# A projection in three fp32r matmuls instead of one float32 matmul, with its low parts made on GpSimd

## The chip, the cores and the metric

One Trainium2 chip, 8 cores, all running the same program on one sequence each; nothing is exchanged between them. The time is the device time in microseconds of the slowest core. TensorE does the matmuls into PSUM, VectorE (DVE in the profile), ScalarE (ACT) and GpSimd (POOL) do elementwise work, SyncE (SP) issues the loads and stores.

## What is computed

Two layers on 512 tokens of 256 numbers per core, each as x = x + layernorm(layer(layernorm(x))). The first is a Mamba-2 block with 4 heads of 128, state 64; the second a mixture of 16 experts (176 wide, 4 per token) with a shared expert of 704. The part that the change touches is the end of the first layer:

```python
yg = y * silu(z)                                  # 512 tokens x 512
var = mean(yg * yg, axis=-1)
attn = (yg * rsqrt(var + 1e-5) * norm_w) @ W_out  # 512 x 256
x = x + layernorm(attn)
h = layernorm(x)                                  # what the experts read
```

Since a layernorm follows, the kernel projects `yg` unscaled, with `norm_w` multiplied into `W_out`, and brings the row's mean square in as a term of the layernorm's epsilon.

## The kernel before

The tokens are worked on in four chunks of 128 (`q` = 0 to 3), in two pairs (`PAIR` = 2). Every engine has its program written out by hand, in one block each; an engine runs its instructions strictly in that order, and semaphores tie the engines together. So the order of the work is the order of the calls in the text, and a wait holds up all that stands behind it on its engine.

**High and low parts.** Most matmuls are done in fp32r with each operand split: a copy to fp32r is the high part, the rest (operand minus high part) the low part. A product is then three matmuls: high by high, high by low, low by high (`three`, L1013 to L1017). For the input projection's weights (`win_hi`, `win_lo`, `high_win` on ScalarE, `split_win` on GpSimd, L348 to L350), the experts' weights (`high_weights` L508 to L515, `low_weights` L375 to L377) and the hidden activations (`hidden_high`, `hidden_low`) this is so. The output projection is an exception: `project_out` (L1164) multiplies `yg` by `w_o` in float32, one matmul for each of the 4 heads, 128x256 out. A float32 matmul stands in the profile as two records.

**The scan.** A chunk goes through `turn_x`, `log_decay`, `scan_inside`, `scan_carried` and `next_state` on TensorE (L1106 to L1162), with `decay` on ScalarE and `scale_x`, `decay_scores`, `decay_b`, `decay_c`, `carry_on` on VectorE. `skip_path(q)` and `gate(q)` (VectorE, L749 to L762) make `yg[q % 2]`: two buffers for four chunks.

**After `yg`.** Three things read it: `squares(q)` on ScalarE (L517, `ysq`), from which GpSimd's `squares(q)` (L379 to L389) makes two additions, 128x256 and 128x128, and TensorE's `sum_squares(q)` (L1181) one column; and `project_out(q)`. Then, per pair, `out_stats(i)` on VectorE (L764 to L781) takes the statistics of the projections in PSUM and adds the mean square to make `ve1`; `power_1(i)` on GpSimd (L391) raises it to -0.5 (`rs1`); `residual(i)` (L787) makes `x1`; `residual_stats`, `norm_stats`, `power_2` and `normalise(i)` (VectorE and ScalarE) make the normalised chunk, `turn_x2(i)` transposes it on TensorE, and `high_x2`, `low_x2` split it. Only then can `up(s)` for that half begin.

**The order on TensorE around it** (L1199 to L1223): scan of chunks 0 and 1, then `project_out(0)`, `project_out(1)`, then `log_decay_from_start(2)`, `sum_squares` of both, `next_state(1)`, `turn_x(3)`, `scan_inside(2)`, `log_decay(3)` (which waits for `x1_done` of the first pair, because its bank holds projection 1), and so on to `turn_x2(0)` and `scan_inside(3)`. Then come the expert steps `s`: `up(s)` (gate and up matmuls of a chunk of hidden columns), `down(s - 2)`. The shared expert has 6 chunks (`EARLY` = 6) and is done for the first half of the tokens (steps 0 to 5) and then for the second (6 to 11); `after_up` hangs other work behind a step: behind `up(0)` the function `rest_of_scan` (L1303) does `scan_carried(3)`, `project_out(2)`, `project_out(3)` and both `sum_squares`. `route(0)`, `turn_x2(1)` stand behind `up(4)`, `route(1)` ahead of `up(6)`, and `turn_logits` in the middle of `up(6)`. From the logits VectorE finds the four best experts, `comb_t` goes to DRAM and comes back spread over the rows (`spread`), and the routed steps, 22 chunks for all tokens, need it.

**GpSimd's order** (L402 to L427): the low parts of the input weights, then the four `masks` (`seg_hi`, `seg_lo`, 8 instructions, behind VectorE's `a_lo`), `rw_lo`, `skip(0)`, `skip(1)`, the multiplication of `norm_w` into `w_o` (L409), `skip(2)`, `skip(3)`, `squares(0)`, `squares(1)`, `power_1(0)`, `low_weights(0)`, `power_2(0)`, `low_weights(1)`, `low_weights(2)`, `squares(2)`, `squares(3)`, `low_weights(3)`, `power_1(1)`, `low_weights(4)`, `power_2(1)`, `low_weights(5)`, and then the rest of the low weights. While GpSimd is idle ahead of the masks, VectorE does the taps of the convolution (L670) and the small instructions that lead to `a_lo`: `dt_neg` (L680), `dt_nabs` (L682), `dt` (L686), `a_dt`, `a_hi`, `a_lo`; ScalarE's exponent and logarithm, `conv_start` and the SiLU of `bc_act` (L482) stand behind `dt_nabs`.

Of the kernel before, what the change touches and what calls it, by code (L numbers as in the profile page):

```python
# [14 lines left out]
P = 128  # L15
# [3 lines left out]
PAIR = QS // 2  # L19
GATES = EXPERTS + 2  # L20
# [71 lines left out]
def sandwich_kernel(nc, x, w_in, w_out, small_d, gates_w, moe_w, ident_d, causal_d, later_d, index_d, out):  # L92
# [44 lines left out]
    with whole:  # L137
# [22 lines left out]
        w_o = alloc("w_o", [P, HEADS, D_MODEL])  # L160
        rw_raw = alloc("rw_raw", [P, KD, GATES])
# [30 lines left out]
        yg = [alloc(f"yg{i}", [P, HEADS, P]) for i in range(2)]  # L192
        ysq = [alloc(f"ysq{i}", [P, HEADS, P]) for i in range(2)]
# [85 lines left out]
        with nc.Block() as block:  # L279
            @block.sync  # L280
            def _(sp):
# [47 lines left out]
                for q in (0, 1, 3, 2):  # L329
                    sp.wait_ge(sem(f"final_done{q}"), 1)  # L330
                    sp.dma_start(out[tokens(q), :], final[:, q, :]).then_inc(sem("out_stored"), 16)
# [3 lines left out]
            def _(pool):  # L335
# [42 lines left out]

                def squares(q):  # L379
# [21 lines left out]

                for q in range(QS):  # L402
                    masks(q)
                pool.wait_ge(sem("rw_hi_done"), 1)
# [3 lines left out]
                pool.wait_ge(sem("wo_loaded"), 16)  # L408
                nc.gpsimd.tensor_tensor(w_o[:], w_o[:], over(norm_col, D_MODEL), ALU.mult).then_inc(sem("w_o_done"), 1)  # L409
                skip(2)  # L410
                skip(3)
                squares(0)
# [5 lines left out]
                low_weights(2)  # L418
                squares(2)
                squares(3)  # L420
# [12 lines left out]
            def _(act):  # L433
# [83 lines left out]
                def squares(q):  # L517

                    act.wait_ge(sem("yg_done"), q + 1)
                    if q >= 2:  # L520
                        act.wait_ge(sem("sq_pair_done"), q - 1)
# [74 lines left out]
                high_weights(3)  # L596
                silu_gate(0)
                squares(2)
# [19 lines left out]
                for q in (0, 1, 3, 2):  # L618
                    act.wait_ge(sem("shiftf_done"), q // PAIR + 1)
                    nc.scalar.activation(centred_out[:, q, :], out_cols(q), ACT.Identity, bias=shiftf[:, q:q + 1]).then_inc(sem(f"centred_out_done{q}"), 1)  # L620

            @block.vector
            def _(dve):
# [131 lines left out]
                def gate(q):  # L755
                    dve.wait_ge(sem("y_sum_done"), q + 1)
                    if q >= 2:

                        dve.wait_ge(sem("ysq_done"), q - 1)
                        dve.wait_ge(sem("projected"), q - 1)  # L760
# [187 lines left out]
                gate(3)  # L948
                out_stats(1)
                hidden(1)  # L950
                residual(1)
                hidden_low(1)
                residual_stats(1)
                hidden(2)
                norm_stats(1)
                hidden_low(2)
# [49 lines left out]
                for q in (0, 1, 3, 2):  # L1006
                    dve.wait_ge(sem("rsf_done"), q // PAIR + 1)
                    dve.wait_ge(sem(f"centred_out_done{q}"), 1)
# [376 lines left out]
```

## Time and profile before

| | us |
|---|---|
| median of 3 runs | 188.15 (186.2 to 188.42) |
| the profiled execution | 187.71 |
| its span, core 6, the slowest | 185.9 |
| spans of the eight cores | 180.7 to 185.9 |
| VectorE, ScalarE, GpSimd busy | 110.4, 87.0, 82.8 |
| granted TensorE clock, mean of a core | 0.966 to 0.991 |
| load of `w_o`, issue to landing | 9.2 |

The span goes from a core's first to its last instruction; the device time has 1.8 us around it. Times in the rows are from the start of the span. PE is TensorE's matmuls, PEld its weight loads. Records of one engine overlap a little, since a matmul's record holds its way through the array too; the distance of two starts tells what one costs. In a timeline, "idle before <- releaser" is how long the engine stood still ahead of the instruction and what ended that.

### The profile page before, as it was taken

What the parts mean: (1) busy time and instruction counts of PE and PEld (TensorE: products, weight loads), DVE (VectorE), ACT (ScalarE), POOL (GpSimd) and SP (SyncE); (2) the same over time, 40 slices, a digit from 0 to 9 for tenths busy, and PEclk for the clock granted to TensorE, in tenths of its full rate; (3) what the DMA queues carried; (4) which work ended last, traced back from release to release, by engine and by line L of the source; (5) the groups of instructions that cost most, each with busy time, mean ns of one, the idle gap of its engine ahead of it and who ended that gap; (6) DMA issues with size and microseconds to landing.
All of it is one profiled execution on the core that took longest, in us unless ns stands there. A gap on an engine that the chain in (4) does not pass through costs nothing.

```text
span 185.9 us, 2865 instructions; the slowest of 8 cores (180.7 to 185.9 us)
## 1 busy us (share of the span) xinstructions
PE 171.9 (92%) x1018; PEld 147.2 (79%) x1018; DVE 110.4 (59%) x246; ACT 87.0 (47%) x153; POOL 82.8 (45%) x73
## 2 busy tenths in 40 slices
PE   5459999998999999999799999999999999999980
PEld 4346878887789999998588888888888888888870
DVE  1578886968775757832557754555545544455564
ACT  3142869962662454372264645444455444442231
POOL 2347199955838600065056454443333344440011
PEclk9957999999999999999889999999999999999997
DMA  5860720000340430009936577554555655210003
GB/s 119 205 209 0 254 56 0 5 0 0 97 134 9 162 88 0 5 21 100 301 115 218 161 194 198 166 147 141 144 150 164 141 177 203 72 56 5 0 0 113
DMA packets 11359, 20.14 MB, mean 108 GB/s; under 512 B 1856, under 2 KB 4544, under 8 KB 11344
## 3 DMA queue, kind: packets, MB, share of 16 engines
q1 hardware_dynamic: 10912, 19.80, 38.9%
q10 hardware_dynamic: 432, 0.15, 0.4%
q8 instruction: 8, 0.13, 0.3%
q14 instruction: 7, 0.06, 0.1%
HBM read 19.12 MB, written 0.56 MB: 106 GB/s over the span
## 4 chain that ended last, share of the span: by engine, by line
PE 76%; DVE 8%; DMA 8%; issue 2%; ACT 2%; POOL 1%; POOLq 1%; DVEq 0%; SPq 0%
PE bank L1015 16%; PE bank L1016 15%; PE bank L1017 15%; PE bank L1267 6%; PE bank L1269 6%; PE bank L1268 6%; DMA spread<-comb_scratch 4%; PE bank L1178 4%; DMA x_in<-in_x 3%; PE bank L1118 2%; DVE bank L930 1%; DVE x_norm L640 1%; PE bank L1133 1%; PE bank L1161 1%; DVE seg_lo L942 1%
## 5 line engine op out<-in xcount | busy, mean ns | idle before, releaser
L377 POOL TENSOR_TENSOR w_lo<-win_raw,w_hi 128x768 fp32r<-128x768 f32 x15 | 27.7, 1849 | 35.5 <-ACT w_hi L515 34.9
L576 ACT ACTIVATE seg_hi<-bank 128x512 fp32r<-128x512 f32 (+2 forms) x34 | 17.8, 523 | 48.7 <-DVE bank L930 48.6
L377 POOL TENSOR_TENSOR win_lo<-win_raw,win_hi 128x768 fp32r<-128x768 f32 (+1 forms) x13 | 23.5, 1807 | 27.3 <-ACT win_hi L515 26.7
L927 DVE TENSOR_TENSOR weighted<-bank,spread 128x512 f32<-128x512 f32 x22 | 15.2, 692 | 27.8 <-ACT bank L566 23.0
L1015 PE MATMUL bank<-xt_hi,win_hi 128*128 128x512 f32 (+2 forms) x82 | 31.0, 378 | 0.1
L942 DVE TENSOR_TENSOR seg_lo<-bank,seg_hi 128x512 fp32r<-128x512 f32 (+2 forms) x34 | 20.3, 597 | 18.2 <-ACT seg_hi L576 17.9
L1016 PE MATMUL bank<-xt_lo,win_hi 128*128 128x512 f32 (+2 forms) x82 | 30.4, 370 | 0.0
L1017 PE MATMUL bank<-xt_hi,win_lo 128*128 128x512 f32 (+2 forms) x82 | 30.1, 368 | 0.0
L1015 PE MATMUL bank<-xt_hi,w_hi 128*128 128x512 f32 (+1 forms) x72 | 26.8, 372 | 1.7 <-DVE bank L930 1.3
L1016 PE MATMUL bank<-xt_lo,w_hi 128*128 128x512 f32 (+1 forms) x72 | 26.4, 367 | 0.0
L1017 PE MATMUL bank<-xt_hi,w_lo 128*128 128x512 f32 (+1 forms) x72 | 26.2, 364 | 0.0
L930 DVE TENSOR_TENSOR bank<-weighted,bank 128x512 f32<-128x512 f32 (+2 forms) x34 | 20.4, 601 | 6.3 <-PE bank L1017 3.6
L566 ACT ACTIVATE bank<-bank 128x512 f32<-128x512 f32 x22 | 12.8, 583 | 12.6 <-PE bank L1017 12.6
L1017 PEld LDWEIGHTS bank<-xt_hi,win_lo 128*128 128x128 f32 (+1 forms) x82 | 15.8, 193 | 3.0 <-issue 0.3
L1015 PEld LDWEIGHTS bank<-xt_hi,win_hi 128*128 128x128 f32 (+1 forms) x82 | 15.8, 193 | 2.9 <-DVE xt_lo L644 0.4
L1016 PEld LDWEIGHTS bank<-xt_lo,win_hi 128*128 128x128 f32 (+1 forms) x82 | 15.8, 193 | 2.1 <-issue 0.2
L1015 PEld LDWEIGHTS bank<-xt_hi,w_hi 128*128 128x128 f32 x72 | 13.9, 193 | 4.0 <-issue 2.0
L1267 PE MATMUL bank<-w_hi,seg_hi 128*128 128x256 f32 x60 | 16.9, 282 | 0.0
L1268 PE MATMUL bank<-w_lo,seg_hi 128*128 128x256 f32 x60 | 16.9, 282 | 0.0
L1269 PE MATMUL bank<-w_hi,seg_lo 128*128 128x256 f32 x60 | 16.9, 282 | 0.0
L1017 PEld LDWEIGHTS bank<-xt_hi,w_lo 128*128 128x128 f32 x72 | 14.0, 194 | 2.2
L1016 PEld LDWEIGHTS bank<-xt_lo,w_hi 128*128 128x128 f32 x72 | 14.0, 195 | 1.8
(169 smaller groups left out, 334.2 us busy)
## 6 DMA issues: line engine op xcount, KB each, us to landing
win_raw<-in_moe SPq DMA_DIRECT2D x27, 384.0 KB, 3.8
spread<-comb_scratch SPq DMA_DIRECT2D x8, 256.0 KB, 4.2
spread<-comb_scratch SPq DMA_DIRECT2D x4, 224.0 KB, 4.0
spread<-comb_scratch SPq DMA_DIRECT2D x4, 192.0 KB, 4.3
spread<-comb_scratch SPq DMA_DIRECT2D x4, 160.0 KB, 3.8
x_in<-in_x SPq DMA_DIRECT2D x2, 256.0 KB, 4.4
win_raw<-in_W_in SPq DMA_DIRECT2D x2, 256.0 KB, 7.5
win_raw<-in_W_in SPq DMA_DIRECT2D x1, 512.0 KB, 9.1
```

What stands on the lines that cost most here:

```text
L377: nc.gpsimd.tensor_tensor(w_lo[slot_of(c)][:, w_cols(c)], raw[c % RAW_SLOTS][:, w_cols(c)], f32(w_hi[slot_of(c)][:, w_cols(c)]), ALU.subtr ...
L566: nc.scalar.activation(p_g[b][:], p_g[b][:], ACT.Silu).then_inc(sem("silu_g_done"), 1)
L576: nc.scalar.activation(h_hi[s % H_SLOTS][rows, cols], hidden_bank(s)[rows, cols], ACT.Copy).then_inc(sem("h_hi_done"), 1)
L927: nc.vector.tensor_tensor(weighted[b][:], p_g[b][:], spread[r % SPREAD_SLOTS][:], ALU.mult).then_inc(sem("weighted_done"), 1)
L930: nc.vector.tensor_tensor(hidden_bank(s)[rows, cols], weighted[b][rows, cols], hidden_bank(s)[rows, cols], ALU.mult).then_inc(sem("hidden_ ...
L942: nc.vector.tensor_tensor(h_lo[s % H_SLOTS][rows, cols], hidden_bank(s)[rows, cols], f32(h_hi[s % H_SLOTS][rows, cols]), ALU.subtract).the ...
L1015: nc.tensor.matmul(dst, lh, rh, start=start, stop=False)
L1016: nc.tensor.matmul(dst, lh, rl, start=False, stop=False)
L1017: return nc.tensor.matmul(dst, ll, rh, start=False, stop=stop)
L1267: nc.tensor.matmul(dst, hh[:, tokens(q)], hi, start=(s == (0, EARLY)[q // PAIR] and q % PAIR == 0), stop=False, skip_group_check=True)
L1268: nc.tensor.matmul(dst, hh[:, tokens(q)], lo, start=False, stop=False, skip_group_check=True)
L1269: last = nc.tensor.matmul(dst, hl[:, tokens(q)], hi, start=False, stop=(s in (EARLY - 1, FIRST_ROUTED - 1, len(STEPS) - 1)), skip_group_ch ...
```

## The change

The projection is done as the other products are, by three fp32r matmuls for each head. For that `w_o_hi` and `w_o_lo` are made once, and `yg_hi`, `yg_lo` for each chunk: the high part on ScalarE ahead of its square, the low part on GpSimd (`low_y`). `gate(q)` waits for `yg_lo_done` where it waited for `projected`; ScalarE and GpSimd wait for `projected` before they reuse their buffers. On GpSimd the multiplication into `w_o` and the high part move ahead of the masks, the low part of `w_o` behind them, and `low_y(0)`, `low_y(1)` stand ahead of `squares(0)`. ScalarE's `squares(2)` moves ahead of `silu_gate(0)`. VectorE does `hidden(1)`, `hidden_low(1)` ahead of `out_stats(1)`. On TensorE `next_state(1)` moves ahead of `project_out(0)` and `turn_x(3)` between the two projections; of the second pair, `project_out(3)` and both `sum_squares` move behind `up(1)`. The last stores keep their order (0, 1, 3, 2), under one semaphore in place of four.

```diff
+                def low_y(q):
+                    pool.wait_ge(sem("yg_hi_done"), q + 1)
+                    if q >= 2:
+                        pool.wait_ge(sem("projected"), q - 1)
+                    nc.gpsimd.tensor_tensor(yg_lo[q % 2][:], yg[q % 2][:], f32(yg_hi[q % 2][:]), ALU.subtract).then_inc(sem("yg_lo_done"), 1)
...
+                pool.wait_ge(sem("wo_loaded"), 16)
+                nc.gpsimd.tensor_tensor(w_o[:], w_o[:], over(norm_col, D_MODEL), ALU.mult).then_inc(sem("w_o_scaled"), 1)
+                pool.wait_ge(sem("w_o_scaled"), 1)
+                nc.gpsimd.tensor_copy(w_o_hi[:], w_o[:]).then_inc(sem("w_o_hi_done"), 1)
                 for q in range(QS):
                     masks(q)
+                pool.wait_ge(sem("w_o_hi_done"), 1)
+                nc.gpsimd.tensor_tensor(w_o_lo[:], w_o[:], f32(w_o_hi[:]), ALU.subtract).then_inc(sem("w_o_done"), 1)
...
                 skip(1)
-                pool.wait_ge(sem("wo_loaded"), 16)
-                nc.gpsimd.tensor_tensor(w_o[:], w_o[:], over(norm_col, D_MODEL), ALU.mult).then_inc(sem("w_o_done"), 1)
                 skip(2)
                 skip(3)
+                low_y(0)
+                low_y(1)
                 squares(0)
                 squares(1)
...
+                low_y(2)
                 squares(2)
+                low_y(3)
                 squares(3)
...
                     act.wait_ge(sem("yg_done"), q + 1)
+                    if q >= 2:
+                        act.wait_ge(sem("projected"), q - 1)
+                    nc.scalar.activation(yg_hi[q % 2][:], yg[q % 2][:], ACT.Copy).then_inc(sem("yg_hi_done"), 1)
...
                 high_weights(3)
+                squares(2)
                 silu_gate(0)
-                squares(2)
                 hidden_high(0)
...
                         dve.wait_ge(sem("ysq_done"), q - 1)
-                        dve.wait_ge(sem("projected"), q - 1)
+                        dve.wait_ge(sem("yg_lo_done"), q - 1)
...
                 gate(3)
+                hidden(1)
+                hidden_low(1)
                 out_stats(1)
-                hidden(1)
+                hidden(2)
                 residual(1)
-                hidden_low(1)
+                hidden_low(2)
                 residual_stats(1)
-                hidden(2)
                 norm_stats(1)
-                hidden_low(2)
...
                 def project_out(q):
-                    pe.wait_ge(sem("yg_done"), q + 1)
+                    pe.wait_ge(sem("yg_lo_done"), q + 1)
...
+                    hi, lo = yg_hi[q % 2], yg_lo[q % 2]
                     for h in range(HEADS):
-                        last = nc.tensor.matmul(p_v[q], yg[q % 2][:, h, :], w_o[:, h, :], start=(h == 0), stop=(h == HEADS - 1), skip_group_check=True)
+                        nc.tensor.matmul(p_v[q], hi[:, h, :], w_o_hi[:, h, :], start=(h == 0), stop=False, skip_group_check=True)
+                        nc.tensor.matmul(p_v[q], hi[:, h, :], w_o_lo[:, h, :], start=False, stop=False, skip_group_check=True)
+                        last = nc.tensor.matmul(p_v[q], lo[:, h, :], w_o_hi[:, h, :], start=False, stop=(h == HEADS - 1), skip_group_check=True)
...
-                for q in range(PAIR):
-                    project_out(q)
+                next_state(1)
+                project_out(0)
+                turn_x(3)
+                project_out(1)
                 log_decay_from_start(2)
                 for q in range(PAIR):
                     sum_squares(q)
-                next_state(1)
-                turn_x(3)
                 scan_inside(2)
...
                 def rest_of_scan():
                     scan_carried(QS - 1)
-                    for q in range(PAIR, QS):
-                        project_out(q)
+                    project_out(PAIR)
+
+                def last_projection():
+                    project_out(QS - 1)
                     for q in range(PAIR, QS):
                         sum_squares(q)
 
-                after_up = {0: rest_of_scan, EARLY + 2: lambda: mark(0), FIRST_ROUTED: lambda: mark(1)}
+                after_up = {0: rest_of_scan, 1: last_projection, EARLY + 2: lambda: mark(0), FIRST_ROUTED: lambda: mark(1)}
```

## Rows read from the trace of the kernel before

**Rows 1.** The page's first part: busy time, share of the span, instructions

```profile
PE 171.9 (92%) x1018; PEld 147.2 (79%) x1018; DVE 110.4 (59%) x246; ACT 87.0 (47%) x153; POOL 82.8 (45%) x73
```

**Rows 2.** The chain that ended last, in order of time: start, duration, what

```profile
38.25 3.65 PE bank L1178 x16
...
44.38 0.79 DVE x L791 x2
...
45.30 0.47 PE bank L1060
...
53.72 3.73 PE bank L1178 x16
```

**Rows 3.** Busy time by stretch: us; PE, PEld, DVE, ACT, POOL; clock; DMA

```profile
57.65:72.00 14.35, 14.35 (x122) 13.80 (x122) 9.19 (x30) 6.71 (x19) 5.99 (x5) 1.00 0.29 84
```

**Rows 4.** Timeline of TensorE: start, duration, engine, line, what

```profile
60.55 0.28 PE L1267 MATMUL bank<-w_hi,seg_hi 128*128 128x256 f32 x1
...
61.27 0.28 PE L1015 MATMUL bank<-xt_hi,win_hi 128*128 128x256 f32 x1
...
91.24 0.69 PE L1015 MATMUL bank<-xt_hi,w_hi 128*128 128x512 f32 x1 [1.31 <-DVE bank L930]
```

**Rows 5.** Timeline of ScalarE

```profile
23.41 0.62 ACT L482 ACTIVATE bc_act<-conv 128x512 f32<-128x512 f32 x1
...
37.50 0.61 ACT L522 ACTIVATE ysq<-yg 128x512 f32<-128x512 f32 x1
```

**Rows 6.** Timeline of GpSimd

```profile
0.74 0.53 POOL L336 MEMSET seg_hi<- 128x512 f32 x1 [0.29 <-POOLq L1376]
...
13.65 1.27 POOL L350 TENSOR_TENSOR win_lo<-win_raw,win_hi 128x512 fp32r<-128x512 f32 x1 [2.55 <-ACT win_hi L444]
15.56 2.39 POOL L350 TENSOR_TENSOR win_lo<-win_raw,win_hi 128x1024 fp32r<-128x1024 f32 x1 [0.63 <-DVE win_hi L648]
22.66 1.04 POOL L367 TENSOR_TENSOR seg_hi<-causal,a_hi 128x512 fp32r<-128x512 f32 x1 [4.71 <-DVE a_lo L693]
...
32.88 1.90 POOL L409 TENSOR_TENSOR w_o<-w_o,small 128x1024 f32<-128x1024 f32 x1
...
38.19 0.73 POOL L384 TENSOR_TENSOR sq_pair<-ysq 128x256 f32<-128x256 f32 x1 [1.41 <-ACT ysq L522]
38.99 0.46 POOL L389 TENSOR_TENSOR sq_sum<-sq_pair 128x128 f32<-128x128 f32 x1
...
43.27 0.70 POOL L393 TENSOR_TENSOR rs<-ve,power 128x2 f32<-128x2 f32 x1 [1.54 <-DVE ve L781]
...
57.30 1.84 POOL L377 TENSOR_TENSOR win_lo<-win_raw,win_hi 128x768 fp32r<-128x768 f32 x1
```

**Rows 7.** Timeline of VectorE

```profile
13.70 1.78 DVE L648 CAST win_hi<-win_raw 128x1024 fp32r<-128x1024 f32 x1
...
19.47 0.17 DVE L682 TENSOR_TENSOR dt_nabs<-dt_y,dt_neg 128x16 f32<-128x16 f32 x1
...
39.02 0.69 DVE L762 TENSOR_TENSOR yg<-bank,gate_z 128x512 f32<-128x512 f32 x1
...
43.02 0.16 DVE L781 SCALAR_TENSOR_TENSOR ve<-sse,mv 128x2 f32<-128x2 f32 x1
...
51.93 0.68 DVE L762 TENSOR_TENSOR yg<-bank,gate_z 128x512 f32<-128x512 f32 x1
...
58.46 0.69 DVE L781 SCALAR_TENSOR_TENSOR ve<-sse,mv 128x2 f32<-128x2 f32 x1
...
68.31 0.42 DVE L942 TENSOR_TENSOR seg_lo<-bank,seg_hi 128x256 fp32r<-128x256 f32 x1 [0.45 <-ACT seg_hi L576]
```

**Rows 8.** DMA issues: count, KB each, median us from issue to landing

```profile
c_act<-bc_act SPq DMA_DIRECT2D x2, 128.0 KB, 2.3
```

**Rows 9.** Busy time by stretch, columns as in rows 3, behind TensorE's pause

```profile
88.00:97.00 9.00, 7.69 (x35) 6.13 (x34) 4.95 (x8) 3.51 (x6) 2.01 (x2) 0.81 0.66 201
```

**Rows 10.** Timeline of TensorE on core 4, behind its pause

```profile
95.04 0.47 PE L1015 MATMUL bank<-xt_hi,win_hi 128*128 128x512 f32 x1 [1.49 <-DVE bank L930]
```

More of the change, by code:

```diff
@@ L19 @@
 PAIR = QS // 2
+LAST_ORDER = (0, 1, 3, 2)
 GATES = EXPERTS + 2
@@ L160, in sandwich_kernel @@
         w_o = alloc("w_o", [P, HEADS, D_MODEL])
+        w_o_hi = alloc("w_o_hi", [P, HEADS, D_MODEL], F32R)
+        w_o_lo = alloc("w_o_lo", [P, HEADS, D_MODEL], F32R)
         rw_raw = alloc("rw_raw", [P, KD, GATES])
@@ L192, in sandwich_kernel @@
         yg = [alloc(f"yg{i}", [P, HEADS, P]) for i in range(2)]
+        yg_hi = [alloc(f"yg_hi{i}", [P, HEADS, P], F32R) for i in range(2)]
+        yg_lo = [alloc(f"yg_lo{i}", [P, HEADS, P], F32R) for i in range(2)]
         ysq = [alloc(f"ysq{i}", [P, HEADS, P]) for i in range(2)]
@@ L328, in _ @@
                         load_raw(W_SLOTS + RAW_SLOTS + r)
-                for q in (0, 1, 3, 2):
-                    sp.wait_ge(sem(f"final_done{q}"), 1)
+                for q in LAST_ORDER:
+                    sp.wait_ge(sem("final_done"), LAST_ORDER.index(q) + 1)
                     sp.dma_start(out[tokens(q), :], final[:, q, :]).then_inc(sem("out_stored"), 16)
@@ L616, in _ @@
                         turn_comb()
-                for q in (0, 1, 3, 2):
+                for q in LAST_ORDER:
                     act.wait_ge(sem("shiftf_done"), q // PAIR + 1)
-                    nc.scalar.activation(centred_out[:, q, :], out_cols(q), ACT.Identity, bias=shiftf[:, q:q + 1]).then_inc(sem(f"centred_out_done{q}"), 1)
+                    nc.scalar.activation(centred_out[:, q, :], out_cols(q), ACT.Identity, bias=shiftf[:, q:q + 1]).then_inc(sem("centred_out_done"), 1)
             @block.vector
@@ L1005, in _ @@
                 dve.wait_ge(sem("settled"), QS)
-                for q in (0, 1, 3, 2):
+                for q in LAST_ORDER:
                     dve.wait_ge(sem("rsf_done"), q // PAIR + 1)
-                    dve.wait_ge(sem(f"centred_out_done{q}"), 1)
-                    nc.vector.scalar_tensor_tensor(final[:, q, :], centred_out[:, q, :], rsf[:, q:q + 1], x1[:, q, :], ALU.mult, ALU.add).then_inc(sem(f"final_done{q}"), 1)
+                    dve.wait_ge(sem("centred_out_done"), LAST_ORDER.index(q) + 1)
+                    nc.vector.scalar_tensor_tensor(final[:, q, :], centred_out[:, q, :], rsf[:, q:q + 1], x1[:, q, :], ALU.mult, ALU.add).then_inc(sem("final_done"), 1)
             @block.tensor
```

## The prediction

> **What bounds the kernel now.** I read the page first: TensorE is busy for 171.9 of 185.9 us [rows 1]. So most of the span is TensorE's own work, and what matters is whether it pauses. I then read the chain that ended last through the stage of the change. From 38.25 to 45 us it goes through both projections, VectorE's residual (44.38) and then `log_decay(3)`, which had to wait for `x1_done` (45.30); at 53.72 the chain is in projections 2 and 3 [rows 2]. From 57.65 to 72.00 TensorE is busy for 14.35 of 14.35 us [rows 3]. In that stretch it has no slack to give: a pause inserted before it moves everything behind it. The one pause after it, 1.31 us ahead of 91.24 [rows 4], ends with the table of expert weights coming back from DRAM. The chain to that table begins at `turn_logits`, inside TensorE's order, so it moves with TensorE and the pause stays.
>
> **Part 1, the matmuls.** The float32 projection takes 3.65 us for two chunks, eight matmuls [rows 2], so 0.456 us each and 1.83 us a chunk. The new one does 12 fp32r matmuls of 128x256 a chunk. Six such matmuls of `down` start at 60.55 and the next group starts at 61.27 [rows 4]: 0.12 us each, 1.44 us a chunk. TensorE saves 0.39 us a chunk, 1.6 us in all. That is the whole gain.
>
> **Part 2, the low part on the first pair.** Before a projection there is now a copy on ScalarE, about 0.62 us (the square of the same tile takes 0.61 at 37.50 [rows 5]), and then a subtraction on GpSimd: 128x512 took 1.27 us [rows 6]. With the handovers of about 0.08 us that is 2.0 us that did not exist. Chunk 0: ScalarE is free for it at 37.50, `yg_hi` is there at 38.12, the low part at 39.5, and TensorE starts the projection at 39.6 in place of 38.25. `next_state(1)`, 0.6 us, now fills the start of that wait; 0.7 us stay idle. The projection ends at 41.05, `turn_x(3)` at 41.65. Chunk 1: `yg` is done at 39.71 [rows 7], `yg_hi` at 40.4, the low part at 41.75, so the projection runs from 41.8 to 43.3, where it ended at 41.9.
>
> The squares are later still. On GpSimd they stand behind both `low_y`: the pair of additions took 0.73 us and 0.46 us, from 38.19 on [rows 6], 1.27 with the handover. Two of them from 41.75 end at 44.3, and `sum_squares(1)` at 44.6. `ve` ran at 43.02 [rows 7] and will run at 44.95: 1.9 us late. `rs1` came at 43.97 [rows 6], 0.4 before the residual used it at 44.38 [rows 2], since the state update and the carried decay stood ahead on VectorE. They still do; they take 0.93 us, in which GpSimd makes `rs1` (0.7). So the residual starts at about 46.0 instead of 44.3: **+1.65 us**. `log_decay(3)` waits for it (it was already the wait at 45.30), and everything up to `up(0)` moves by that. Bounds: if GpSimd's low part cost only what the 256-wide addition does (0.73 us) it would be +0.6; if both squares and low parts run a tenth slower, +2.0.
>
> **Part 3, the second pair.** I count in the old times, with the shift added at the end. `yg` of chunk 2 is done at 52.61 [rows 7]; `yg_hi` 53.27, low part 54.65, projection 54.75 to 56.25 where TensorE would have begun at 53.72 [rows 2]: idle 1.05. ScalarE now squares chunk 2 ahead of `silu_gate(0)`, so that gate comes only at 53.75, and with it `hidden(0)`, `hidden_low(0)` and, behind them on VectorE, `skip_path(3)` and `gate(3)`: `yg` of chunk 3 at 56.8, some 1.5 us later than now. Its copy ends at 57.45 and its low part at 58.85. TensorE has done `up(1)` by 57.7 and waits 1.2 us. Projection 3 then ends at 60.4, the squares (GpSimd until 60.1) let `sum_squares` end at 60.7, and `up(2)` ends at about 62.15 where it ended at 60.55 [rows 4]: +1.6 (idle 1.05 + 1.2 + 0.1, less the two savings of 0.39). Behind that, GpSimd does `low_weights(3)`, 1.84 us [rows 6], between the late squares and `power_1(1)`; so `rs1` comes at 62.7, the residual ends at 63.65 and the normalised chunk starts at 66.2: later than TensorE's +1.6 allows. ScalarE's `normalise(1)` holds `silu_gate(3)` behind it; I follow it to `hidden_low(4)` at about 70.5 to 70.95 (68.31 to 68.73 before [rows 7], with TensorE taking it up at 68.79), so `down(4)` is 2.1 us late. **+2.1 us**, bounds +1.0 (the pauses filled except the first) and +2.8.
>
> **Part 4, the weights.** GpSimd's 4.71 us of idle time ahead of the masks (22.66) receives the multiplication, 1.90 us, and the copy to `w_o_hi` [rows 6]. No row has a GpSimd copy of 128x1024. Above it is bounded by the two-input subtraction, 2.39 us, below by twice the memset of 128x512 (0.53), so 1.05 [rows 6]. I take 1.1, because a copy reads one input as the memset reads none, where the subtraction reads two. Both fit into the idle time, and the masks would not move by themselves. `w_o_lo`, 2.39 us, takes the place of the multiplication (1.90) in the queue: GpSimd is free 0.5 us later, at 37.3, still ahead of `low_y(0)`. The weights' load is issued ahead of all this (9.2 us to landing), so nothing waits for it.
>
> But VectorE has small instructions in just that stretch. The `ve` of 128x2, with both inputs in SBUF, took 0.16 us at 43.02 with GpSimd idle, and 0.69 at 58.46 [rows 7]: it ended at 59.15, and the GpSimd subtraction that ran since 57.30 ended at 59.14 [rows 6]. The SBUF-to-SBUF cast of `win_hi` began at 13.70, 0.05 us behind a GpSimd subtraction of 1.27 us, and took 1.78 [rows 7]. So such instructions end only when GpSimd's does. `dt_neg` and `dt_nabs` (19.47 [rows 7]) are of both kinds. `dt_neg` will wait for the multiplication's end at 19.8; the copy starts then, and `dt_nabs` ends with it, at 21.1 instead of 19.64. ScalarE's exponent, the next `conv_start`, the table load and `bc_act` (23.41 [rows 5]) follow, 1.0 us late, after a short wait for TensorE there is used up. `bc_act` then ends at 25.05, and TensorE wants it at 24.7; the copy of its half lands 2.3 us after it [rows 8], at 27.4, and TensorE would want that at 26.7: **+0.75 us**. Bounds: 0 if the two slip between GpSimd's instructions, +2.05 if the copy takes 2.39.
>
> The Trainium skill (SBUF — State Buffer, Who interferes with whom) says that GpSimd and VectorE's second port pair hold an exclusive lock for a whole instruction, and that the later one blocks fully. The trace agrees, with 0.69 against 0.16 us. By that rule Part 4 costs its 0.75 us; by durations added up alone it would cost nothing, and the sum would be 191.4.
>
> The Trainium skill (GPSIMD Engine Reference, When to use GPSIMD) calls one-input work there roughly line rate; at its 1.2 GHz that is an estimate of 0.85 us for the copy, and the sum would be 0.2 us less.
>
> **Sum.** 0.75 + 1.65 + 2.1 = 4.5 us on the profiled execution's 187.71, of which 185.9 is the span: 192.2 us. That execution lies 0.4 below the median of the runs shown. The names of the semaphores at the end of the kernel change nothing: the same waits in the same order.
>
> **Rivals.**
> *The pauses vanish (other side).* If TensorE's own work sets the end at every step, the moved `next_state`, `turn_x(3)` and `up(1)` cover the hops, and the 1.6 us saved show: 186.1. For it: 92% busy. Against it: chunk 0's hop takes 2.0 us from 37.50 and its cover ends at 38.85; it decides at a hop of 1.35 us or less, which a 1.27 us subtraction alone nearly uses up.
> *Only the first pair pays.* The second pair's delays meet slack that I don't see, such as `up(1)` and `hidden` being reordered well: 187.7 + 1.65 + 0.2, about 189.6.
> *No collision in Part 4*, 191.4. For it: the small instructions may fall into GpSimd's gaps. Against it: the collision is the same on all cores, since both sides shift with the input's arrival.
> *The clock falls.* At 91.24, after 1.31 us of idleness, the first matmul takes 0.69 us [rows 4], and over 88 to 97 us the granted clock is 0.81 [rows 9], a part of them at 1.2 and the rest at 2.4 GHz: 9 us less a fifth, about 1.7 us lost. On core 4 a matmul behind a pause of 1.49 us takes 0.47 [rows 10], and the clock there stays full. The change adds pauses of 0.7 to 1.3 us in front of dense work. One more such fall gives 193.8.
>
> **How the numbers follow.** Forecast as summed (190.5 to 194) 0.42; no collision 0.20; clock fall on top 0.13; only the first pair 0.15; pauses vanish 0.10. Two per cent of 188.15 is 3.8 us, about what a measurement of this kernel can tell from no change; it lies at 191.9. Slower by more than that: 0.32 of the first, 0.05 of the second, all 0.13 of the third, 0.50. Faster: 0.05, from the last two. The rest, 0.45, is within. The range goes from 188.0 (half of the first-pair case's distance left out) to 196.5 (copy at 2.39, 193.5, with a clock fall and the upper bounds of Part 3).
>
> **What would show it.** Right: the projection as 12 matmuls 0.12 us apart; TensorE idle behind `low_y` in front of projections 0, 2 and 3, with 0.7, 1.0 and 1.2 us; `ve` some 1.9 us later against the second `yg`; `dt_nabs` over 1 us long; `up(2)` later against `up(0)` by 1.6. Wrong: projections with no idle time in front, `log_decay(3)` as early after `yg` as now, `dt_nabs` at 0.17 us, or `hidden_low(4)` no later than `up(2)`.

## The result, and the profile after

The changed kernel takes 192.9 us (median of 4 runs, 192.31 to 193.63) where the kernel before took 187.43 beside it (186.2 to 188.42): a ratio of 1.034, with an interval of 1.030 to 1.039. Slower by 5.5 us. The profiled execution took 192.83; its slowest core is again core 6, with a span of 191.0 us (186.5 to 191.0 over the eight). In some executions the cores of one die show a lower clock than the others and the time is longer; the ratios leave these out and the medians do not, so the two can differ a little. The kernel before was measured again beside the experiments, with a median of 186.45 us (kernels 1 to 3 and 5), 186.65 (6 to 9) and 186.62 (4 and 10).

The page of the changed kernel, first part (columns as in [rows 1]) and the line of the granted clock in 40 slices of the span, tenths of full speed:

```profile
PE 172.7 (90%) x1034; PEld 148.5 (78%) x1034; DVE 111.7 (58%) x246; ACT 88.7 (46%) x157; POOL 91.1 (48%) x79
...
PEclk9859999999669999999999999999999999999998
```

The line of the clock in the kernel before:

```profile
PEclk9957999999999999999889999999999999999997
```

TensorE's busy time has hardly changed, although its matmuls became cheaper: the clock shows two slices at 0.6, about 48 to 57 us into the span, where the kernel before has 0.9 (the low figures at the start stand in both). The rest of the 5.1 us of span is idle time of TensorE. Its timeline on core 6 shows where (columns as in [rows 4]):

```profile
18.00 0.41 PE L1105 MATMUL bank<-ident,dt_rows 4*128 4x4 f32 x4
...
31.28 0.60 PE L1135 MATMUL bank<-ident,conv 128*128 128x128 f32 x4
...
39.89 0.39 PE L1201 MATMUL bank<-w_o_hi,yg_hi 128*128 128x256 f32 x1 [0.68 <-POOL yg_lo L388]
40.11 0.28 PE L1202 MATMUL bank<-w_o_lo,yg_hi 128*128 128x256 f32 x1
40.23 0.28 PE L1203 MATMUL bank<-w_o_hi,yg_lo 128*128 128x256 f32 x1
...
47.57 0.48 PE L1082 MATMUL bank<-seg_hi,later_r 128*128 128x512 f32 x1 [1.39 <-DVE x L813]
...
54.44 0.55 PE L1037 MATMUL bank<-xt_hi,w_hi 128*128 128x256 f32 x1
...
58.48 0.39 PE L1201 MATMUL bank<-w_o_hi,yg_hi 128*128 128x256 f32 x1 [0.20 <-POOL yg_lo L388]
...
62.59 0.39 PE L1201 MATMUL bank<-w_o_hi,yg_hi 128*128 128x256 f32 x1 [1.03 <-POOL yg_lo L388]
...
65.98 0.28 PE L1292 MATMUL bank<-w_hi,seg_hi 128*128 128x256 f32 x1
...
76.20 0.42 PE L1310 MATMUL bank<-ident,logit_rows 18*128 18x18 f32 x4
```

Three of the four projections begin on `yg_lo`, GpSimd's low part, and `log_decay(3)` (47.57) waits 1.39 us for `x`, the residual of the first pair. The same marks in the kernel before, as far as they do not stand ahead already (`log_decay(3)` was at 45.30 [rows 2], the first `down` at 60.55 [rows 4]):

```profile
18.61 0.41 PE L1083 MATMUL bank<-ident,dt_rows 4*128 4x4 f32 x4
...
31.07 0.60 PE L1113 MATMUL bank<-ident,conv 128*128 128x128 f32 x4
...
45.30 0.47 PE L1060 MATMUL bank<-seg_hi,later_r 128*128 128x512 f32 x1 [0.51 <-DVE x L791]
...
50.65 0.36 PE L1015 MATMUL bank<-xt_hi,w_hi 128*128 128x256 f32 x1 [0.39 <-DVE xt_lo L823]
...
70.41 0.42 PE L1285 MATMUL bank<-ident,logit_rows 18*128 18x18 f32 x4
```

The distances of these starts, in us. Core 3 is the one core of the changed kernel whose clock was full through all five stretches; in the kernel before all cores agree within 0.07 in each of them.

| stretch | before | after, core 3 | after, core 6 | predicted change |
|---|---|---|---|---|
| turning `dt_rows` to `turn_x(0)` | 12.46 | 12.46 | 13.28 | +0.75 |
| to `log_decay(3)` | 14.23 | 16.13 | 16.29 | +1.65 |
| to `up(0)` | 5.35 | 5.34 | 6.87 | 0 |
| to the first `down` | 9.90 | 11.53 | 11.54 | +1.6 |
| to `turn_logits` | 9.86 | 10.23 | 10.22 | +0.5 |
| sum | 51.80 | 55.69 | 58.20 | +4.5 |

So +3.9 us of waits on a core with a full clock, and +6.4 on core 6. What comes behind gives 0.8 back there, since VectorE had the table of expert weights sooner after `turn_logits` (18.43 us for 19.26), and 0.6 was gained before the first row. The third row is the surprise. No wait was added to it; the windows behind the 1.4 us pause, core 6 and then core 3 (columns as in [rows 3]), show why:

```profile
49.00:56.00 7.00, 7.00 (x35) 6.15 (x36) 4.21 (x12) 3.59 (x5) 4.17 (x3) 0.52 0.52 152
```

```profile
49.00:56.00 7.00, 5.73 (x44) 4.56 (x43) 4.79 (x12) 5.02 (x8) 4.80 (x3) 1.00 0.46 139
```

Granted clock 0.52: in nearly the whole window TensorE ran at 1.2 GHz on core 6, and it does 35 matmuls in 7.00 us of busy time where core 3 does 44 in 5.73 at 2.4 GHz. Seven of eight cores fell so, with 6.64 to 8.25 us in the third row.

The timelines of GpSimd and of VectorE on core 6, from the stretch ahead of the scan and from the first pair:

```profile
17.70 1.89 POOL L414 TENSOR_TENSOR w_o<-w_o,small 128x1024 f32<-128x1024 f32 x1
19.65 1.04 POOL L416 CAST w_o_hi<-w_o 128x1024 fp32r<-128x1024 f32 x1
...
38.56 1.27 POOL L388 TENSOR_TENSOR yg_lo<-yg,yg_hi 128x512 fp32r<-128x512 f32 x1 [0.25 <-ACT yg_hi L541]
40.82 1.28 POOL L388 TENSOR_TENSOR yg_lo<-yg,yg_hi 128x512 fp32r<-128x512 f32 x1 [0.99 <-ACT yg_hi L541]
42.06 0.74 POOL L395 TENSOR_TENSOR sq_pair<-ysq 128x256 f32<-128x256 f32 x1
```

```profile
18.65 0.97 DVE L702 TENSOR_SCALAR dt_neg<-dt_y 128x16 f32<-128x16 f32 x1
19.65 1.06 DVE L704 TENSOR_TENSOR dt_nabs<-dt_y,dt_neg 128x16 f32<-128x16 f32 x1
...
39.38 0.69 DVE L784 TENSOR_TENSOR yg<-bank,gate_z 128x512 f32<-128x512 f32 x1
...
45.49 0.16 DVE L803 SCALAR_TENSOR_TENSOR ve<-sse,mv 128x2 f32<-128x2 f32 x1
...
74.11 0.42 DVE L964 TENSOR_TENSOR seg_lo<-bank,seg_hi 128x256 fp32r<-128x256 f32 x1 [0.45 <-ACT seg_hi L598]
```

`dt_neg` ends with GpSimd's multiplication and `dt_nabs` with its copy, as Part 4 forecast. But only core 6 shows the second: `dt_neg` is 0.27 to 1.18 us long on all eight, `dt_nabs` 1.06 on core 6 and 0.17 or 0.18 on the other seven, whose first row of the table is 12.46 to 12.63. On cores 2, 3, 5 and 7 the copy had begun ahead of `dt_neg`, and it was `dt_neg` that ended with it. On cores 0, 1 and 4 the copy and `dt_nabs` start in the same hundredth of a microsecond, as on core 6, and yet `dt_nabs` is short. Core 0, VectorE and then GpSimd:

```profile
18.16 0.18 DVE L704 TENSOR_TENSOR dt_nabs<-dt_y,dt_neg 128x16 f32<-128x16 f32 x1
```

```profile
18.16 1.09 POOL L416 CAST w_o_hi<-w_o 128x1024 fp32r<-128x1024 f32 x1
```

### The profile page after: what moved, and what is told of

It is laid out like the page before. It is cut to its first block, busy times and chain, and to the rows that moved or that the text cites. A ratio compares the mean times of both kernels' runs of the same rounds, so it can differ in the third digit from the quotient of the medians.

```text
span 191.0 us, 2909 instructions; the slowest of 8 cores (186.5 to 191.0 us)
## 1 busy us (share of the span) xinstructions
PE 172.7 (90%) x1034; PEld 148.5 (78%) x1034; DVE 111.7 (58%) x246; ACT 88.7 (46%) x157; POOL 91.1 (48%) x79
## 4 chain that ended last, share of the span: by engine, by line
PE 57%; POOL 11%; DMA 10%; issue 7%; DVE 7%; ACT 4%; SPq 1%; POOLq 1%; DVEq 0%; ACTq 0%
PE bank L1037 12%; PE bank L1038 12%; PE bank L1039 12%; PE bank L1292 5%; PE bank L1293 5%; PE bank L1294 5%; DMA win_raw<-in_moe 5%; POOL w_lo L382 3%; DMA x_in<-in_x 3%; POOL win_lo L382 2%; POOL sq_pair L395 2%; DMA c_act<-bc_act 1%; POOL yg_lo L388 1%; DVE bank L952 1%; DVE x_norm L662 1%
```

## The experiments

The theory after this reading: the low part's way through ScalarE and GpSimd (the hop, below) and the changed order each add waits, and the longer pause ahead of `log_decay(3)` costs the clock on top. The rivals: that the collision with VectorE's small instructions (Part 4) carries a good part, that the order is free, and that the slow clock is of another origin than the pause.

Several experiments use the same filler: 10 matmuls of 128x256 whose result nobody reads, placed where TensorE stands idle. The clock at a place is read on all eight cores of each profiled execution.

**1. The weights alone.** The kernel before, with the split weights made on GpSimd as in the change; the projection stays in float32 and does not read them.

```diff
+                pool.wait_ge(sem("wo_loaded"), 16)
+                nc.gpsimd.tensor_tensor(w_o[:], w_o[:], over(norm_col, D_MODEL), ALU.mult).then_inc(sem("w_o_scaled"), 1)
+                pool.wait_ge(sem("w_o_scaled"), 1)
+                nc.gpsimd.tensor_copy(w_o_hi[:], w_o[:]).then_inc(sem("w_o_hi_done"), 1)
                 for q in range(QS):
                     masks(q)
+                pool.wait_ge(sem("w_o_hi_done"), 1)
+                nc.gpsimd.tensor_tensor(w_o_lo[:], w_o[:], f32(w_o_hi[:]), ALU.subtract).then_inc(sem("w_o_done"), 1)
```

> The kernel before, with nothing but the changed preparation of the output weights (w_o_hi and w_o_lo are made but not used; the projection stays in float32). Theory (GpSimd and VectorE's small instructions exclude each other, and who comes first decides): dt_neg is 0.3 to 1.2 us long on every core; where it ends after GpSimd's copy has started, dt_nabs is about 1 us long and TensorE reaches turn_x(0) about 0.8 us later (13.3 us behind the turning of dt_rows in place of 12.5), on the other cores 12.5 as before. Time 0 to +0.9 us against before, so a ratio of 1.000 to 1.005. Rival (the idle time hides it all): dt_neg and dt_nabs 0.17 us on every core, ratio 1.000.

186.42 us beside 186.45, ratio 0.999 (0.996 to 1.003). `dt_nabs` is long on core 1 (first row of the table 13.18) and on core 3 (12.50), and 0.17 elsewhere. Core 1, VectorE and then GpSimd:

```profile
18.31 1.06 DVE L688 TENSOR_TENSOR dt_nabs<-dt_y,dt_neg 128x16 f32<-128x16 f32 x1
```

```profile
18.31 1.04 POOL L407 CAST w_o_hi<-w_o 128x1024 fp32r<-128x1024 f32 x1
```

Both start in the same hundredth of a microsecond, as on core 6 above, and then the small one waits out the copy. On cores 0, 2, 4, 5 and 7 they start together too, and there `dt_nabs` takes 0.17 or 0.18 us and the copy 1.08 for 1.04. So it is a race behind the multiplication's end, lost on 1 core of 8 after and 2 of 8 here. The changed kernel and kernels 1, 3 and 5 to 8 all prepare the weights like this: `dt_nabs` took 0.89 to 1.06 us on 11 of their 56 cores, and the first row of the table was above 12.75 on three (13.28, 13.18 and 12.91). Part 4 costs a core that loses up to 0.8 us, and the kernel's median nothing.

**2. The order alone.** The changed kernel with the float32 projection of before: no `yg_hi`, `yg_lo`, `w_o_hi`, `w_o_lo`, the multiplication into `w_o` back behind `skip(1)`, and all the new orders.

```diff
-                        nc.tensor.matmul(p_v[q], hi[:, h, :], w_o_hi[:, h, :], start=(h == 0), stop=False, skip_group_check=True)
-                        nc.tensor.matmul(p_v[q], hi[:, h, :], w_o_lo[:, h, :], start=False, stop=False, skip_group_check=True)
-                        last = nc.tensor.matmul(p_v[q], lo[:, h, :], w_o_hi[:, h, :], start=False, stop=(h == HEADS - 1), skip_group_check=True)
+                        last = nc.tensor.matmul(p_v[q], yg[q % 2][:, h, :], w_o[:, h, :], start=(h == 0), stop=(h == HEADS - 1), skip_group_check=True)
```

> The changed kernel with the projection back in float32: no high and low parts of yg or w_o, the multiplication into w_o back at its old place; all changed orders of TensorE, ScalarE and VectorE stay. Theory (the low parts' hop costs, the order is nearly free): turn_x(0) to log_decay(3) 14.2 to 14.9 us (14.2 before, 16.1 after), first up to first down 9.9 to 10.6 (9.9 and 11.5), time +0 to +1.5 us against before. Rival (the order costs by itself, since next_state and turn_x(3) stand in front of the projections and yg of chunk 3 comes late): 15.5 and 11.0 or more, time +3 us or more.

189.69 us, ratio 1.014 (1.008 to 1.021): the order by itself costs 2.7 us by the ratio, 3.2 by the medians. That missed what was expected, 0 to 1.5. On the cores with a full clock `turn_x(0)` to `log_decay(3)` takes 15.05 us for 14.23, and the first `down` to `turn_logits` 10.22 for 9.86: +1.15. The pause ahead of `log_decay(3)`, and the window behind it, core 1:

```profile
44.48 0.48 PE L1065 MATMUL bank<-seg_hi,later_r 128*128 128x512 f32 x1 [1.38 <-DVE x L796]
```

```profile
44.00:54.00 10.00, 9.52 (x48) 8.17 (x49) 6.38 (x19) 4.92 (x8) 5.45 (x5) 0.66 0.35 107
```

`next_state(1)` and `turn_x(3)` used to fill the wait for `x1`. Ahead of and between the projections they delay projection 1, on which `x1` rests, and nothing is left to fill with: the pause is 1.38 us for 0.51, without any low part. Behind it the clock fell on four cores.

**3. The pause filled.** The changed kernel with the filler ahead of `log_decay(3)`.

```diff
                 scan_inside(2)
+                pe.wait_ge(sem("sse_done"), 1)
+                for i in range(10):
+                    nc.tensor.matmul(bank[2][:, 256:512], rows_r[0][:], seg_hi[:, 0, 0:256], start=True, stop=True, skip_group_check=True)
                 log_decay(3)
```

> The changed kernel with ten extra 128x256 fp32r matmuls, 1.2 us, into an unused half of a bank, ahead of log_decay(3), where TensorE stands still for 1.38 us. Their result is not read. Theory (that pause is what drops the clock to 1.2 GHz on seven of eight cores): granted clock 1.00 from 46 to 58 us on all or nearly all cores, log_decay(3) to the first up 5.3 us in place of 6.9 on the slowest; but the first up to the first down stays at 11.5, since the pause ahead of projection 2 is there again. Time 1.3 to 1.7 us below the changed kernel: 191.4, ratio to before 1.021. Rival (the clock falls for another reason, or the pauses altogether): clock 0.5 to 0.8 in that stretch as in the changed kernel, 192.9 or more.

190.8 us, ratio 1.022 (1.017 to 1.027), as expected. TensorE on core 1, and the stretch behind:

```profile
45.25 1.43 PE L1242 MATMUL bank<-seg_hi,rows_r 128*128 128x256 f32 x10
46.87 0.47 PE L1082 MATMUL bank<-seg_hi,later_r 128*128 128x512 f32 x1 [0.19 <-DVE x L813]
```

```profile
50.00:56.00 6.00, 4.84 (x36) 3.90 (x32) 3.80 (x10) 4.15 (x6) 4.17 (x3) 1.00 0.40 118
```

`log_decay(3)` comes no sooner for it, it still waits for `x`, but `log_decay(3)` to `up(0)` is 5.34 to 5.35 us on all eight cores. The useless work makes the kernel 2.1 us faster (192.9 to 190.8; by the two ratios 2.3). That is what the clock behind this pause costs, and it hangs on the pause. One part missed: the clock was expected to be full up to 58 us on nearly all cores, but on cores 2, 3, 4 and 6 it fell behind the next pause, the 0.95 us ahead of projection 2. Core 6:

```profile
55.00:60.00 5.00, 4.08 (x21) 4.08 (x22) 2.15 (x4) 2.89 (x7) 3.30 (x5) 0.66 0.00 1
```

There `up(0)` to the first `down` takes 11.76 to 11.78 us, on the other four 11.53 to 11.55 as in the changed kernel. So that fall costs only 0.2 us, since the slower TensorE has no wait left ahead of projection 3 (1.0 us on the other four), and the 2.1 us are net of it.

**4. The order alone, filled.** Kernel 2 with the filler of kernel 3.

> The order-only kernel (projection in float32, changed orders) with the same ten extra matmuls ahead of log_decay(3); their result is not read. Theory (of the order's 3.2 us only 1.2 are waits and the rest is the clock that falls behind the 1.38 us pause): granted clock 1.00 from 44 to 56 us on all cores, turn_x(0) to turn_logits 40.5 us as in the order-only kernel's cores with a full clock, time 1.1 to 1.6 us above the kernel before, ratio 1.006 to 1.009 in place of 1.0143. Rival (the order costs its 3 us by something else): ratio 1.012 or more.

187.75 us, ratio 1.005 (1.003 to 1.008), at the low end of what was expected. All eight cores show the full-clock distances of kernel 2. So of its 2.7 us by the ratio 1.0 were waits and 1.7 clock. Against kernel 3, which differs from it by the split and the weights' preparation alone, the split costs 3.05 us; by the distances it is 1.08 in the first pair (16.13 less 15.05) and 1.67 in the second (11.53 less 9.86).

**5. The low part on VectorE.** `low_y(q)` there instead of on GpSimd.

```diff
                 gate(0)
+                low_y(0)
                 skip_path(1)
                 gate(1)
                 scale_x(2)
+                low_y(1)
...
                 token_offset(0)
+                low_y(2)
...
                 gate(3)
+                low_y(3)
                 hidden(1)
```

> The changed kernel with low_y on VectorE, behind gate(0), behind scale_x(2), behind token_offset(0) and behind gate(3). Theory (GpSimd's 1.27 us in the hop and the squares queued behind it are what the first pair pays): the low part takes about 0.7 us, the squares are done 2 us earlier, turn_x(0) to log_decay(3) 14.8 to 15.3 in place of 16.1, the pauses ahead of projections 2 and 3 0.4 and 0.4 in place of 0.95 and 1.03, time 2 to 3 us below the changed kernel, about 190.3. Rival (the wait is only exchanged for VectorE's own queue, which is as full there): less than 0.7 us gained.

190.85 us, ratio 1.020 (1.012 to 1.027). It takes 2.0 us off the changed kernel (2.7 by the ratios), but not all of the split's cost. Waits of 0.4 us were expected ahead of projections 2 and 3; on core 5 they are 0.34 and 1.01, so the second missed. In the first pair no projection waits any more; `turn_x(3)` waits 0.26 instead, for `xs`, which `low_y` displaced on VectorE. `turn_x(0)` to `log_decay(3)` takes 15.42, `up(0)` to the first `down` 10.92. The chain of waits on core 5 (engine, what waits, on what; sum, count, longest):

```profile
PE bank L1082 <- DVE x L809: 1.4, 1, 1.4
...
PE bank L1201 <- DVE yg_lo L780: 1.4, 2, 1.0
```

The pause of 1.38 us stays, and the clock fell behind it on 2 cores of 8.

**6. No low part of `yg`.** `low_y` is left out and the third matmul multiplies `yg_hi` by `w_o_hi` once more, so the product lacks the low part of `yg` and counts the high one twice.

```diff
-                    hi, lo = yg_hi[q % 2], yg_lo[q % 2]
+                    hi, lo = yg_hi[q % 2], yg_hi[q % 2]
```

> The changed kernel without the low part of yg: low_y is left out, the third matmul of each head takes the high part again, and the projection waits for ScalarE's copy alone. It leaves out the product of the low part of yg with the weights. Theory (the hop through GpSimd is what the split adds over the order): the waits ahead of projections 0 to 3 fall from 0.67, 0.15, 0.95 and 1.03 us to about 0, 0, 0 and 0.2; turn_x(0) to log_decay(3) 14.9, first up to first down 10.0 or less; but the pause ahead of log_decay(3) stays at 1.38 (the order makes it), and so do clock falls on some of the cores. Time 2 to 3 us under the changed kernel, ratio to before 1.010 to 1.018. Rival (the 12 matmuls or the copy cost more than the float32 ones): ratio above 1.02.

188.92 us, ratio 1.015 (1.010 to 1.020). `turn_x(0)` to `log_decay(3)` takes 14.55 us: with the same matmuls, GpSimd's hop is worth 1.6 us in the first pair (16.13 less 14.55) and 1.1 in the second (11.53 less 10.43). The second is less than expected: projection 3 still waits 0.7 us where 0.2 was expected, and what ends its wait is ScalarE's copy, so its `yg` is late by the new order. The pause of 1.38 us is there too, and the clock fell behind it on 3 of 8.

**7. The first pair in the old order.** The changed kernel with TensorE's order of before in the first pair.

```diff
-                next_state(1)
-                project_out(0)
-                turn_x(3)
-                project_out(1)
+                for q in range(PAIR):
+                    project_out(q)
                 log_decay_from_start(2)
                 for q in range(PAIR):
                     sum_squares(q)
+                next_state(1)
+                turn_x(3)
```

> The changed kernel with TensorE's order of the first pair as before: both projections, log_decay_from_start(2), the squares, next_state(1), turn_x(3). Theory (the moved next_state and turn_x(3) hide nothing that counts, since the residual waits for the squares through GpSimd, and taking them away from behind the squares opens the 1.38 us pause that drops the clock): the waits ahead of projections 0 and 1 grow to 1.3 and 0.7 us, the pause ahead of log_decay(3) shrinks to about 0.5, turn_x(0) to log_decay(3) 16.0 to 16.4 as in the changed kernel, clock 1.00 in 44 to 56 us on most cores. Time 1 to 2 us under the changed kernel. Rival (the moved work did hide 0.6 to 1.2 us of the hop): 17 us in that stretch, time as the changed kernel or above.

191.48 us, ratio 1.026 (1.022 to 1.030), as expected. TensorE on core 1:

```profile
38.20 0.38 PE L1201 MATMUL bank<-w_o_hi,yg_hi 128*128 128x256 f32 x1 [1.26 <-POOL yg_lo L388]
40.47 0.39 PE L1201 MATMUL bank<-w_o_hi,yg_hi 128*128 128x256 f32 x1 [0.59 <-POOL yg_lo L388]
...
46.09 0.47 PE L1082 MATMUL bank<-seg_hi,later_r 128*128 128x512 f32 x1 [0.52 <-DVE x L813]
```

The two waits for the low part are now open, 1.85 us together, yet `log_decay(3)` is only 0.2 us later than with the moves (16.32 against 16.13), and its pause is 0.52 again, with 5.35 us to `up(0)` on all eight cores. The moved calls hid waits at one place and opened one at another; the kernel is 1.4 us faster without them. It is not free of the clock, though. On cores 3, 4 and 6 the clock fell behind the pause of 1.26 us ahead of projection 0 (`turn_x(0)` to `log_decay(3)` is 16.55 to 16.66 us there), and on cores 0, 1, 3, 4 and 5 behind the 0.95 us ahead of projection 2. The first of the two on core 4:

```profile
37.00:43.00 6.00, 4.74 (x25) 4.40 (x25) 3.01 (x5) 4.26 (x8) 4.24 (x6) 0.72 0.00 0
```

**8. The second pair in the old order.** The changed kernel with the second pair's order of before on TensorE, ScalarE and VectorE.

```diff
-                    project_out(PAIR)
-
-                def last_projection():
-                    project_out(QS - 1)
+                    for q in range(PAIR, QS):
+                        project_out(q)
                     for q in range(PAIR, QS):
                         sum_squares(q)
```

> The changed kernel with the second pair's order as before on all engines: project_out(3) and the squares right behind project_out(2), ScalarE's squares(2) behind silu_gate(0), VectorE's out_stats(1) ahead of hidden(1). Theory (up(1) between the projections covers 1.2 us of the hop of chunk 3; but squares(2) ahead of the gate delays yg of chunk 3 by about 1.5 us, so the moves give little in sum): the wait ahead of projection 2 0.95, ahead of projection 3 about 1.1, first up to first down 11.0 to 11.8 in place of 11.53. Time within 0.6 us of the changed kernel. Rival (the reordering of the second pair is what costs): first up to first down under 10.7.

193.22 us, ratio 1.035 (1.031 to 1.039), within 0.6 us of the changed kernel, as expected. Projections 2 and 3 wait 0.96 and 1.55 us; `up(0)` to `turn_logits` takes 21.94 us for 21.76 in the changed kernel. The moves of the second pair gain 0.2.

**9. The split in the second pair alone, and late.** First pair in float32 and in the old order; projection 2 behind `up(1)`, projection 3 behind `up(2)` and `down(0)`, ScalarE's order of before, `w_o_hi` on GpSimd behind `skip(3)` and `w_o_lo` behind `low_weights(2)`.

```diff
-                after_up = {0: rest_of_scan, 1: last_projection,
+                after_up = {0: rest_of_scan, 1: lambda: project_out(PAIR), 2: last_projection,
```

> A version that tries to keep the saved matmul time and hide the hop: first pair in float32 and in the old order, as before; second pair in three fp32r matmuls, projection 2 behind up(1) and projection 3 behind up(2) and down(0); ScalarE's old order, VectorE's new one; w_o_hi made behind skip(3) and w_o_lo behind low_weights(2), both in idle time of GpSimd. Theory (only an unhidden hop costs): no wait ahead of projections 2 and 3, turn_x(0) to log_decay(3) 14.2 and full clock as before, first up to first down without projection 3 8.2 us, and first up to turn_logits 19.0 in place of 19.76 before. Time 0.3 to 0.8 us under the kernel before, ratio 0.996 to 0.998. Rival (the later x1 of the second pair delays turn_x2(1) by more than that): first up to turn_logits over 20, ratio above 1.002.

188.05 us, ratio 1.008 (1.005 to 1.010). That missed: 0.3 to 0.8 us under the kernel before were expected. No projection waits any more, but `up(0)` to `turn_logits` takes 21.37 us for 19.76. TensorE on core 5:

```profile
61.25 0.38 PE L1034 MATMUL bank<-xt_hi,win_hi 128*128 128x256 f32 x1 [0.74 <-POOL win_lo L382]
...
63.98 0.38 PE L1034 MATMUL bank<-xt_hi,win_hi 128*128 128x256 f32 x1 [0.35 <-POOL win_lo L382]
```

It waits for the experts' low weights instead, `low_weights` on GpSimd, which now stand behind `w_o_lo`, `low_y` and the squares, and ahead of 70.16 another 0.40 us for VectorE's `seg_lo`. So the split's cost has moved from one place in the queues to the next. That no other place in this stretch would do was not tried.

**10. The pause of the kernel before, filled.** The kernel before has a pause of 1.3 us ahead of the routed steps, with a clock of 0.81 behind it on core 6 [rows 4, 9]. The filler goes in there. Its matmuls start sums in a bank in which `mark(0)` has set marks, and so change the output columns held there.

```diff
+                    if s == FIRST_ROUTED + 2:
+                        pe.wait_ge(sem("shared_gated"), 1)
+                        for i in range(10):
+                            nc.tensor.matmul(bank[0][:, 256:512], rows_r[0][:], xt_hi[:, 0, 0:D_MODEL], start=True, stop=True, skip_group_check=True)
                     up(s, amid_up.get(s))
```

> The kernel before with ten extra matmuls (1.2 us) ahead of the second routed up, where on four cores of eight in its profile TensorE waits 1.1 to 1.5 us for the spread weights and on two of them the clock falls; their result is not read. Theory (a pause behind which the clock falls is worth filling if the filler costs only waiting time): clock 1.00 from 88 to 98 us on all cores, 0 to 1.2 us under the kernel before, ratio 0.994 to 1.000. Rival (the wait falls at another step on many executions, so that the filler is mostly added work): ratio 1.002 to 1.006.

186.69 us beside 186.62, ratio 1.000 (0.997 to 1.003). The granted clock of 88 to 98 us is 1.00 on all eight cores. In the profiled execution of the kernel before, only cores 5 and 6 were below full there (0.83), so there was little to win back in the median. No version was found that beats the kernel before.

## Why it came out so, step by step

**Part 1** (matmuls, -1.6 us in all). The step held: twelve matmuls 0.12 us apart, as the timeline shows from 40.11 on.

**Part 2** (first pair, +1.65). The places were right: 0.68 us of idle time ahead of projection 0 (0.7 forecast), and from the second `yg` to `ve` 2.1 us more than before (1.9 forecast). The term measured +1.90 on core 3, within its bounds. What the step took for a gain was not one: `next_state(1)` "fills the start of that wait", but kernels 2 and 7 show that the fill is paid back in front of `log_decay(3)`, so that the moves are worth 0.2 us with the split and cost 0.8 without it. The step followed `x1` and never asked how long TensorE would stand idle ahead of it. That could be had: two calls, of together 1.2 us by its own numbers, left the place where TensorE had been idle for 0.51 us.

**Part 3** (second pair, +2.1). It held: +1.63 at the first `down` (1.6 forecast) and +0.37 behind it, waits of 0.95 and 1.03 us on core 3 and of 1.03 ahead of projection 3 on core 6 (1.05 and 1.2 forecast), `hidden_low(4)` 2.0 us later against `up(0)`. On core 6 the wait ahead of projection 2 was only 0.20, because `up(0)`, at the slower clock, ran longer and absorbed it (2.36 us for 1.60 on core 3).

**Part 4** (weights, +0.75). The mechanism was found right and its size wrong. The copy took 1.04 us (1.1 taken), and the instruction after it ended with it where it lost the race, at +0.82 on core 6. But "the collision is the same on all cores" was false: `dt_nabs` escaped on 13 of the 16 cores of the changed kernel and kernel 1, on eight by coming first at an equal start and on five because `dt_neg` had already waited the copy out. In the median it costs nothing; that rival had been given 0.20. The Trainium skill (SBUF — State Buffer, Who interferes with whom) says that of VectorE and GpSimd whoever issues first has the shared ports for its whole instruction and the other blocks. The trace agrees for `dt_neg`, 0.97 us and over with GpSimd's multiplication; of `dt_nabs` behind the copy it agrees on three cores, with 1.03 to 1.06 us.

The Trainium skill (GPSIMD Engine Reference, When to use GPSIMD) calls one-input work roughly line rate, from which the prediction estimated 0.85 us for the copy; it took 1.04, and the measurement decides.

**The clock** was the step that failed. It was a rival with 0.13, priced at 1.6 to 1.7 us, and it happened: the clock fell on seven of eight cores in the profiled execution, and filling the pause takes 2.1 us off the time (kernel 3). The prediction named pauses of 0.7 to 1.3 us as the danger; in the changed kernel it was the one of 1.38 us ahead of `log_decay(3)`, which it did not foresee. That the pauses ahead of the projections can do it too shows only in kernels 3, 7 and 8, where the 0.95 us ahead of projection 2 were followed by a fall on 4, 5 and 1 cores, at 0.2 us each in kernel 3.

So 192.2 was near 192.9 partly by luck: 0.75 us too much in Part 4 stood against a clock that was left out. The account that the runs bear: 187.43 us, +1.15 for the order's waits and +2.75 for the split's (both on full-clock cores) give 191.3, for the 190.8 of kernel 3; +2.1 for the clock gives 193.4, for 192.9 measured. The 0.5 us too much are of the size of what core 6 gained behind `turn_logits`; no experiment takes them apart.

One sum of the prediction does not come out: by its own terms the upper end of the range is 195.9 (193.5, a fall of 1.7 and 0.7 more in Part 3), not 196.5.

## What to carry to other kernels

A split that makes a matmul cheaper puts two engines in a row ahead of it; where the operand is produced just in time, count that hop (here 2.0 us against 0.39 us saved a chunk) before the matmuls. When a call is moved to fill a wait, look at the wait that it filled until now, and at the length of the pause that opens there. And where a pause ahead of dense work cannot be filled with anything useful, test with useless matmuls whether the clock is part of its price, and see whether the clock then falls at the next pause.

## What the hardware showed that was not expected

A single pause of about a microsecond was enough for the clock to fall, but its length did not decide whether it did. Where TensorE stood idle ahead of `log_decay(3)` for 1.38 us (the changed kernel and kernels 2, 5, 6 and 8), the clock behind fell on 7, 4, 2, 3 and 4 cores, 20 of 40. Where it stood for 0.52 us or less (the kernel before, as profiled ahead of the prediction, and kernels 1, 3, 4, 7, 9 and 10), it fell on none of 56, at the same work behind it. Elsewhere a shorter pause did it, 0.95 us ahead of projection 2, on 4 cores of kernel 3, 5 of kernel 7 and 1 of kernel 8. And a longer one did not: ahead of the routed steps of the kernel before the clock fell behind 1.31 and 1.36 us and stayed full behind 1.13, 1.42, 1.49 and 1.52. Why one core fell and its neighbour did not was not settled.

A 16-element instruction of VectorE can wait out a whole one of GpSimd, or pass ahead of it, by hundredths of a microsecond. On 10 cores of the changed kernel and kernel 1, `dt_nabs` and GpSimd's copy started in the same hundredth: on 8 `dt_nabs` took 0.17 or 0.18 us and the copy 1.08 or 1.09, on 2 `dt_nabs` took 1.06 and the copy 1.04. On one core it started 0.04 us behind the copy and took 1.03.
